# Masks and x stores in the first stage, residuals added by TensorE in PSUM, quantising on ScalarE and VectorE, in a two-layer decoder

## The chip, the cores and the metric

One core of one Trainium2 chip runs the whole program. The metric is the time of one execution on the device, in microseconds. The engines are called TensorE (PE in the profile; PEld is its loading of weights), VectorE (DVE), ScalarE (ACT), GpSimd (POOL) and SyncE (SP, which here only issues DMAs). Each takes its instructions in the order in which they are written, and waits on semaphores.

## The reference, cut to what matters

There are 16 examples of 256 tokens by 128 channels (x) and 64 context rows each. Layer 0 is causal attention with 16 heads of 8 channels, a convolution over three tokens, a second causal attention over the convolved rows, cross attention to the context, and a gated feed-forward part whose activations and weights are rounded to whole numbers of at most 127 steps:

```
def _act_fake_quant(x, clip_factor):
    scale = jax.nn.sigmoid(clip_factor) * jnp.max(jnp.abs(x)) / QMAX
    return jnp.clip(_ste_round(x / scale), -QMAX - 1.0, QMAX) * scale
```

The maximum goes over all 16 examples, once for x and once for the hidden h. So nothing may be quantised before the last example has passed: this cuts the kernel into stages. Layer 1 is a Mamba block (a causal convolution over four tokens, then for 256 channels and 16 states a scan along the tokens, `h = dA * h + bx`), then a decoder block: masked self attention, cross attention and feed-forward, each followed by

```
x = layernorm(x + sublayer(x)) * g + b
```

and at last another feed-forward part with its own norm. The masks are products of a 256 by 256 mask and one row per example, turned into additions of minus 1e9 or so to the scores.

## The kernel before, in words

**Stages.** A loading block; the first stage (all attention of layer 0, 27 steps); a joint that works out the scale of x (`activation_scale(amax_x, 0)`) and loads the second set of weights; the middle stage (gate and up products, SiLU, h); a joint that works out the scale of h (`activation_scale(amax_h, 1)`); the last stage (27 steps: the down product, Mamba, the decoder block, the last feed-forward). Between the blocks stands a barrier of all engines.

**Steps.** In the first and the last stage each step works on up to 12 examples at once, example `s - lag` in unit `lag`. For each engine the order of all units in a step is written out by hand (`on(b3, residual, 1, "mo", x1)`), and so is the PSUM bank of each product (the tables `STEP_A` and `STEP`: name, lag, bank, width; some 70 in the last stage). A product waits until its bank's last reader has signalled `evac`, a reader until `filled`.

**What the change touches.** The middle stage's masks: GpSimd makes two products per example (`products`, L1450 and L1453) and one of the two biases (L1458), ScalarE the other (`masks`, L1416), SP stores them (L1478); the row masks come in one load (L1468), and x goes out in one store (L1469) ahead of the stores of h (L1473). VectorE quantises x (L1347, L1348), multiplies gate and up (L1361) and takes the maximum (L1364); for example b it waits for the store of h of example b - 2. At the end GpSimd multiplies some weights (L1462, L1464).

In the last stage SP loads h (`load_h`, L2429), GpSimd quantises it in two passes over 768 columns (`quantise`, L2374, L2375), ScalarE subtracts the rounding constant (`quantised`, L1880), TensorE multiplies (`down`, L1516). The Mamba part runs per example in eight chunks: GpSimd makes the inputs (L2368), ScalarE the decays (L1874), VectorE scans (L2158) and multiplies by C (L2167), GpSimd folds (L2385), TensorE sums (L1568). The five sub-layers' products `mo`, `o1`, `o3`, `f2` and `g2` come out of `pe_tokens` (L467) and are added by VectorE to the base (`residual`, `added`, L2114) before its statistics (L2103, L2106). Where there is a bias, GpSimd has made base plus bias beforehand (`bias`, L2349, and `bias4`, L2355). GpSimd then makes the reciprocal deviation (`scale`, L2314 to L2317), and ScalarE applies it (`apply`, L1929) from the tile `xs8[k]`.

In the first stage GpSimd zeroes the causal triangle of the weights (`causal`, L1149) and scales norms (L1171 to L1174). SP stores and reloads the queries and keys (L1209, L1213). TensorE begins an example's scores with a mask product (L604) that waits for these loads.

Of the kernel before, what the change touches and what calls it, by code (L numbers as in the profile page):

```python
# [46 lines left out]
LATE = 3  # L47
# [37 lines left out]
OFF2, N2 = offsets(PACK2)  # L85
OFFB, NB = offsets(PACKB)


def plan(stages):

    used, turn, out = {}, {}, {}
    for name, lane, n, ring in stages:
# [26 lines left out]
STEP = [("pr5", 4, 3, 2), ("g2", 8, 6, 1), ("pr6", 4, 3, 2), ("cm0", 5, 1, 2), ("xT1", 3, 0, 1), ("pr7", 4, 6, 2),  # L119
# [11 lines left out]
STEPS = B + 11  # L131
# [24 lines left out]
def program(nc, x, ctx_in, ff_rows, pack1, pack2, packb, x_dram, h_dram, mask_dram, bc_dram, rows_dram, out):  # L156
    stack = ExitStack()
    with stack:
# [96 lines left out]
        hidden = sb("hidden", [128, 1])  # L255
        dA = sb("dA", [128, 2, 2, 2, S])
# [10 lines left out]
        products = [mtmp, yv]  # L267
        ff_all = pT[:, :, :, :].rearrange("p k h s -> p (k h s)").rearrange("p (b s) -> p b s", b=B)
# [74 lines left out]
        mask_used = sems2("mask_used")  # L343
        h_ready = sems2("h_ready")
        h_stored = sems2("h_stored")
        rows_loaded = sem("rows_loaded")
        x_stored = sem("x_stored")
        mask_stored = sems2("mask_stored")
# [13 lines left out]
        hq_rounded = sem("hq_rounded")  # L362
        folded = sem("folded")
# [16 lines left out]
        rest_loaded = stack.enter_context(nc.semaphore("rest_loaded"))  # L380
        all_sems = range(sems[0].num, sems[-1].num + 1)
# [9 lines left out]
        def cb(name, rows=128):  # L391
            at, n = OFFB[name]
            return wb[0:rows, at:at + n]

# [99 lines left out]
        with nc.Block() as block:  # L494
            @block.sync
            def _(sp):
# [4 lines left out]
                sp.dma_start(x_all[:, 4:2 * B, :], xv[:, 4:2 * B, :]).then_inc(rest_loaded, 16)  # L501
                sp.dma_start(w1[:, NA:N1], pack1[:, NA:N1]).then_inc(rest_loaded, 16)
# [3 lines left out]
            def _(eng):  # L506
# [4 lines left out]
                nc.gpsimd.memset(unround[:, :], -ROUND)  # L511
                nc.gpsimd.memset(hidden[:, :], -PADNEG)
# [34 lines left out]

        def live(b):
            return 0 <= b < B
# [17 lines left out]
        with nc.Block() as block:  # L567
            @block.tensor
            def _(pe):
                def transpose_x(b):  # L570
                    if b >= 2:
                        pe.wait_ge(rest_loaded, 32)
                    pe_transpose_x(pe, UA["xT", b], x_all[:, 2 * b:2 * b + 2, :])
# [410 lines left out]
            def _(eng):  # L984
# [84 lines left out]
                def weights(part):  # L1069
# [5 lines left out]
                    if part == 0:  # L1075
                        eng.wait_ge(rest_loaded, 32)
# [63 lines left out]
            def _(eng):  # L1140
# [10 lines left out]

                def bias0(b):
# [185 lines left out]
        with nc.Block() as block:  # L1338
# [53 lines left out]
            def _(eng):  # L1392
# [30 lines left out]
                for b in range(B):  # L1423
# [11 lines left out]
                    if b >= LATE:  # L1435
                        masks(b - LATE)
# [1198 lines left out]
```

## Time and profile before

| | |
|---|---|
| runs shown | 1808.8 us median of 3 (1807.31 to 1809.73) |
| profiled execution | 1809.52 us, its span 1807.8 us |
| busy over the span | TensorE 83%, VectorE 73%, ScalarE 68%, GpSimd 64% |
| granted TensorE clock | 0.91 of full speed |
| DMA | 154.48 MB; weight load of the middle joint 4105 KB, row masks 2048 KB, x store 2048 KB |

Read the program-wide shares with care: they are means over stages of different kinds. The views below cut the span by stage (`PEclk` is the granted clock, 1.00 being 2.4 GHz), then by group of instructions. In a group's row the number after the bar is busy time in us and the mean of one in ns, then the idle time of the engine just before its instructions and who ended most of it. In a timeline a row is its start, its length, the instruction, and in brackets the idle time before it.

### The profile page before, as it was taken

The page shows a single profiled execution, that of the slowest core. Times are in us where ns is not written, and L with a number is a line of the kernel's source. Part 1 is how long each engine was busy: PE and PEld are TensorE (multiplying, and loading weights), DVE is VectorE, ACT ScalarE, POOL GpSimd, SP SyncE. Part 2 cuts the span into 40 slices and gives each one's busy share as a digit, 9 for nine tenths or more (in the row PEclk, how much of TensorE's full clock was granted, in tenths as well). Part 3 has the DMA queues.
Part 4 walks back from the last instruction along what each step waited for, and adds up shares of the span by engine and source line. Part 5 has one row for each costly group of instructions (what it writes and reads, how often), then busy time and mean ns, then how long its engine had stood idle before and what let it go on. Part 6 is the DMA issues. An engine that isn't in the chain of part 4 may idle for free.

```text
span 1807.8 us, 40414 instructions
## 1 busy us (share of the span) xinstructions
PE 1491.9 (83%) x14189; PEld 827.9 (46%) x14189; DVE 1320.7 (73%) x2509; ACT 1229.5 (68%) x2589; POOL 1160.4 (64%) x1559
## 2 busy tenths in 40 slices
PE   4899999999998633247889999999999999988964
PEld 2355555555555322123445455554555455544443
DVE  3467778777776347079889999999998999986431
ACT  1367676676666346366678888898888888885552
POOL 0134334344443218498768899999999999885464
PEclk9699999999999655668889999999999999999886
DMA  3111111111110054243333333342333323230100
GB/s 113 39 41 61 41 50 58 38 50 59 40 50 26 19 227 183 81 138 114 107 106 129 118 107 117 100 144 98 114 114 109 124 92 125 90 126 19 30 18 9
DMA packets 129734, 154.48 MB, mean 85 GB/s; under 512 B 26496, under 2 KB 99328, under 8 KB 129024
## 3 DMA queue, kind: packets, MB, share of 16 engines
q1 hardware_dynamic: 129536, 151.90, 25.9%
q8 instruction: 117, 1.92, 0.4%
q14 instruction: 81, 0.66, 0.1%
HBM read 121.44 MB, written 30.41 MB: 84 GB/s over the span
## 4 chain that ended last, share of the span: by engine, by line
PE 23%; POOL 18%; issue 8%; DVE 6%; ACT 3%; DMA 1%; SPq 0%; POOLq 0%; ACTq 0%; DVEq 0%
POOL x_all L2368 5%; POOL dA L2385 3%; PE banks L1568 3%; POOL rstd L2316 3%; PE banks L467 3%; PE banks L1777 2%; PE banks L1615 2%; DVE mxn L2216 2%; PE banks L1642 2%; DVE banks L2158 2%; PE banks L1662 1%; PE banks L1621 1%; PE banks L1644 1%; DVE x_all L2167 1%; POOL ve L2315 1%
## 5 line engine op out<-in xcount | busy, mean ns | idle before, releaser
L2158 DVE TENSOR_TENSOR_SCAN banks<-banks,x_all 128x512 f32<-128x512 f32 x256 | 306.4, 1215 | 21.2 <-POOL x_all L2368 13.7
L2368 POOL TENSOR_TENSOR x_all<-bc,ug 128x1024 f32<-128x1024 f32 x128 | 301.2, 2358 | 25.1 <-DMA bc<-bc_dram 19.7
L1027 DVE TENSOR_REDUCE mxn<-banks 128x4 bf16<-128x1024 f32 (+1 forms) x192 | 230.1, 1220 | 108.5 <-PE banks L614 55.4
L1874 ACT ACTIVATE banks<-step,aneg 128x255 f32<-128x255 f32 x512 | 221.0, 465 | 0.4
L1149 POOL TENSOR_SCALAR_AFFINE_SELECT bc<-bc 128x512 f32<-128x512 f32 x128 | 82.0, 641 | 198.4 <-ACT bc L898 197.4
L2385 POOL TENSOR_TENSOR dA<-x_all 128x512 f32<-128x512 f32 x128 | 164.4, 1285 | 19.3 <-DVE x_all L2167 12.3
L2167 DVE TENSOR_TENSOR x_all<-banks,bc 128x512 f32<-128x512 f32 x256 | 168.4, 676 | 9.6 <-POOL dA L2385 6.5
L2216 DVE TENSOR_REDUCE mxn<-banks 128x4 bf16<-128x1024 f32 x128 | 152.5, 1216 | 21.6 <-PE banks L1621 21.0
L1149 POOL TENSOR_SCALAR_AFFINE_SELECT pT<-pT 128x512 f32<-128x512 f32 x128 | 81.9, 641 | 128.4 <-ACT pT L898 126.2
L1568 PE MATMUL banks<-dA,weights 128*128 128x512 f32 x256 | 146.3, 660 | 17.3 <-POOL dA L2385 16.1
L2000 ACT ACTIVATE pT<-banks 128x1024 f32<-128x1024 f32 x128 | 129.4, 1023 | 41.8 <-PE banks L1648 40.7
L898 ACT ACTIVATE bc<-banks 128x768 f32<-128x768 f32 x128 | 101.8, 812 | 27.1 <-PE banks L647 27.0
L898 ACT ACTIVATE pT<-banks 128x768 f32<-128x768 f32 x128 | 100.1, 811 | 26.4 <-PE banks L647 26.2
L1615 PE MATMUL banks<-biases,wb 128*128 128x512 bf16 x256 | 79.8, 394 | 31.2 <-ACT kT L1858 18.1
L2316 POOL TENSOR_TENSOR rstd<-ve,mhalf 128x2 f32<-128x2 f32 x128 | 90.9, 710 | 10.7
L1642 PE MATMUL banks<-biases,wb 128*128 128x512 bf16 x256 | 78.5, 389 | 14.6 <-DVE x_all L2167 5.1
L643 PE MATMUL banks<-nmT,wb 32*128 32x384 bf16 x512 | 76.3, 336 | 5.5 <-ACT pT L898 2.7
L1777 PE MATMUL banks<-kT,weights 128*128 128x256 f32 x256 | 75.4, 423 | 2.7 <-ACT kT L1858 2.1
L2103 DVE BATCH_NORM_STATS2 st<-xs 128x6 f32<-128x128 f32 x256 | 61.7, 283 | 19.7 <-POOL xs L2342 16.4
L912 ACT ACTIVATE kT<-banks 128x512 f32<-128x512 f32 x64 | 38.5, 601 | 45.3 <-PE banks L665 44.6
L1662 PE MATMUL banks<-pT,va 128*9 128x256 f32 x1024 | 65.9, 387 | 0.4 <-DVE mxn L2225 0.4
L2114 DVE TENSOR_TENSOR xs<-banks,xb 128x256 f32<-128x256 f32 x64 | 26.5, 414 | 52.9 <-PE banks L467 52.6
(318 smaller groups left out, 3806.1 us busy)
## 6 DMA issues: line engine op xcount, KB each, us to landing
bc<-bc_dram SPq DMA_DIRECT2D x128, 512.0 KB, 4.4
qks<-rows_dram SPq DMA_DIRECT2D x300, 64.0 KB, 2.4
rows_dram<-hl SPq DMA_DIRECT2D x32, 256.0 KB, 2.4
dA<-rows_dram SPq DMA_DIRECT2D x128, 64.0 KB, 2.4
h_dram<-bc SPq DMA_DIRECT2D x16, 384.0 KB, 2.3
hin<-h_dram SPq DMA_DIRECT2D x16, 384.0 KB, 3.1
weights<-in_pack_dram SPq DMA_DIRECT2D x1, 4105.0 KB, 12.7
rows_dram<-hin SPq DMA_DIRECT2D x32, 128.0 KB, 1.8
```

Source lines behind the costliest of these rows:

```text
L898: done(act(weights_of(t, k)[:, :, 0:384], double(u)[:, :, 0:384], ACT.Exp, scale=ISQ), evac, u)
L1027: done(reduce_(rows[:, :, at:at + n], double(u).rearrange("p j (g s) -> p j g s", g=n), AX_X, ALU.max, negate=True), evac, u)
L1149: nc.gpsimd.affine_select(p, p, [[0, 2], [0, 2], [1, 128]], ALU.is_ge, no_weight, base=0, channel_multiplier=-1).then_inc(masked["ab".inde ...
L1568: mm(three(bank(u), 2), ident, folds[g % 2], start=(c == 0), stop=False, skip_group_check=True).then_inc(sum_done, 1)
L1874: last = act(states(u)[:, n, 1:S], step[b % 2][:, e, 1:S], ACT.Exp, scale=aneg[:, at:at + 1])
L2000: done(act(pT[:, n % SLOTS, :, :], double(u), ACT.Exp, scale=ISQ), evac, u)
L2158: nc.vector.tensor_tensor_scan(h, h, bx[:, g % 2, 512 * e:512 * e + 512], 0.0, ALU.mult, ALU.add).then_inc(scan_done, 1)
L2167: done(tt(pr[:, g % 2, e, :, :], states(u), bc[:, g % SLOTS, 2:4, :], ALU.mult), evac, u)
L2216: done(reduce_(dst, double(u).rearrange("p j (g s) -> p j g s", g=2), AX_X, ALU.max, negate=True), evac, u)
L2316: settle(gtt(rstd8[k][:, :], ve8[k][:, :], mhalf[:, :], ALU.pow))
L2368: gtt(bx[:, g % 2, :].rearrange("p (e n s) -> p e n s", e=2, n=2), bc[:, g % SLOTS, 0:2, :].unsqueeze(1).broadcast_to([128, 2, 2, S]), ug[ ...
L2385: gtt(folds[g % 2], pr[:, g % 2, :, 0, :], pr[:, g % 2, :, 1, :], ALU.add).then_inc(folded, 1)
```

## The change

In the first stage GpSimd makes both mask biases (`masks`, lag 9), SP stores them (lag 11) and x (lag 10), and x, the rest of the weights, the masks and the row masks are loaded in pieces during its steps. The middle stage keeps only x, gate, up and h; SP there also loads h and x of example 0 for the last stage, and VectorE quantises this h in the joint. In the last stage ScalarE scales h and adds the rounding constant, VectorE clips, ScalarE subtracts; the sums for `mo`, `o1`, `f2` and `g2` are started in PSUM by a product of the base with the identity and, except for `mo`, a one-row product with the bias; VectorE takes its statistics from PSUM, and ScalarE applies the norm from PSUM and frees the bank then. `o3` stays as it was. The order of all engines and the banks of the last stage are new, with 26 steps.

```diff
+                def masks(b):
+                    k = b % 2
+                    if b == 0:
+                        eng.wait_ge(rest_loaded, 32)
+                        settle(gts(mkt, mkt, PADNEG, None, ALU.mult))
+                    eng.wait_ge(rest_loaded, 16 * (3 + b // 4))
+                    if b > 0:
+                        eng.wait_ge(mask_made[0], b)
+                    settle(gtt(mtmp[:, :, :], mk, ff_of(b, 1).broadcast_to([128, 2, S]), ALU.mult))
+                    if b >= 2:
+                        eng.wait_ge(mask_stored[k], 16 * (b // 2))
+                    gts(biases[k][:, 0, :, :], mtmp[:, :, :], -1.0, PADNEG, ALU.add, ALU.mult).then_inc(mask_made[0], 1)
+                    for kb in (0, 1):
+                        last = gts(biases[k][:, 1, kb, :], mkt[:, kb, :], fft[:, b, kb:kb + 1], -PADNEG, ALU.mult, ALU.add)
+                    last.then_inc(mask_made[1], 1)
...
                     on(b6, bias1)
                     on(b3, bias0)
+                    on(b9, masks)
...
                     on(b1, load_keys)
+                    if 1 <= s < 6:
+                        load_x(s - 1)
+                    if 6 <= s < 11:
+                        load_rest(s - 6)
+                    if s == 15:
+                        load_rest(5)
+                    on(b10, store_x)
+                    on(b11, store_masks)
...
-                        sp.dma_start(w1[:, 128:N2], pack2[:, 128:N2]).then_inc(pack2_loaded, 16)
+                        sp.dma_start(w1[:, 128:NM], pack2[:, 128:NM]).then_inc(pack2_loaded, 16)
...
                         ts(dsc[:, :], dsc[:, :], ssc[:, 2:3], None, ALU.mult)
+                        eng.wait_ge(first_loaded, 16)
+                        settle(ts(hin[:, :], hin[:, :], ssc[:, 3:4], QMAX, ALU.mult, ALU.min))
+                        settle(ts(hin[:, :], hin[:, :], -QMAX - 1.0, ROUND, ALU.max, ALU.add))
+                        ts(hqm[:, :, :].rearrange("p t s -> p (t s)"), hin[:, :], ROUND, None, ALU.subtract)
...
-                sp.dma_start(ff_all, ff_rows).then_inc(rows_loaded, 16)
-                sp.dma_start(x_dram, x_all[:, :, :].rearrange("p a c -> p (a c)")).then_inc(x_stored, 16)
...
+                    wait_free(pe, u)
+                    mm(three(r[:, 0:2 * D], 2), ident, base[:, :, :], start=True, stop=False, skip_group_check=True)
+                    if row is not None:
+                        mm(three(r[:, 0:2 * D], 2), one[0:1, :], c2(row, 1).unsqueeze(1).broadcast_to([1, 2, D]),
+                           start=False, stop=False, skip_group_check=True)
+                    for blk in (0, 1):
+                        for t in range(n):
+                            last = mm(r[:, 128 * blk:128 * blk + 128], lhs(t, blk), w(t), start=False,
+                                      stop=(blk == 1 and t == n - 1), skip_group_check=True)
+                    done(last, filled, u)
...
+                def scaled_h(b):
+                    if b == 0:
+                        return
+                    eng.wait_ge(h_loaded, 16 * b)
+                    act(hin[:, :], hin[:, :], ACT.Identity, bias=toround[:, 0:1], scale=ssc[:, 3:4]).then_inc(h_scaled, 1)
...
+                    src = three(bank(UC[SUMS[k], b])[:, 0:2 * D], 2) if k in SUMS else xs8[k]
                     for blk in (0, 1):
-                        last = act(dst[:, blk, :], xs8[k][:, blk, :], ACT.Identity, bias=nmr8[k][:, blk:blk + 1],
+                        last = act(dst[:, blk, :], src[:, blk, :], ACT.Identity, bias=nmr8[k][:, blk:blk + 1],
...
+                def sum_in_psum(b, k):
+                    u = UC[SUMS[k], b]
+                    if b > 0:
+                        wait_applied(eng, b - 1, k)
+                    wait_filled(eng, u)
+                    stats(k, three(bank(u)[:, 0:2 * D], 2))
...
+                def quantise(b):
+                    if b == 0:
+                        return
+                    eng.wait_ge(h_scaled, b)
+                    ts(hin[:, :], hin[:, :], ROUND + QMAX, ROUND - QMAX - 1.0, ALU.min, ALU.max).then_inc(hq_rounded, 1)
...
-                def quantise(b):
-                    eng.wait_ge(h_loaded, 16 * (b + 1))
-                    settle(gts(hin[:, :], hin[:, :], ssc[:, 3:4], QMAX, ALU.mult, ALU.min))
-                    gts(hin[:, :], hin[:, :], -QMAX - 1.0, ROUND, ALU.max, ALU.add).then_inc(hq_rounded, 1)
```

The rest of the diff is the order and the banks. GpSimd's `bias` for `o1` and `f2` and `bias4` are gone; `load_h` and `load_x` load nothing for example 0.

## Rows read from the trace of the kernel before

**Rows 1.** Busy time by stage; for each engine us and count, then clock, DMA.
```profile
11.50:641.70 630.20, 562.52 (x7344) 309.42 (x7344) 410.53 (x795) 377.19 (x656) 225.80 (x417) 0.94 0.15 44
641.70:730.70 89.00, 29.50 (x140) 19.25 (x140) 51.47 (x104) 45.36 (x105) 53.53 (x88) 0.52 0.54 213
...
765.50:1179.00 413.50, 350.76 (x2411) 186.35 (x2412) 369.08 (x605) 326.36 (x745) 360.38 (x340) 0.91 0.36 118
1179.00:1584.30 405.30, 373.48 (x2935) 208.38 (x2934) 370.90 (x695) 348.78 (x799) 380.88 (x456) 1.00 0.35 112
1584.30:1807.80 223.50, 165.06 (x1326) 97.28 (x1324) 109.85 (x282) 117.81 (x265) 125.94 (x237) 0.86 0.12 37
```

**Rows 2.** The same view of one full step (PE, PEld, DVE, ACT, POOL).
```profile
1236.80:1294.70 57.90, 53.31 (x421) 29.82 (x420) 52.98 (x101) 49.87 (x115) 54.95 (x66) 1.00 0.37 115
```

**Rows 3.** Groups of instructions of GpSimd, five steps, 1236.8 to 1526.4.
```profile
L2368 POOL TENSOR_TENSOR x_all<-bc,ug 128x1024 f32<-128x1024 f32 x40 | 94.1, 2357 | 0.4 <-DMA bc<-bc_dram 0.4
...
L2375 POOL TENSOR_SCALAR hin<-hin 128x768 f32<-128x768 f32 x6 | 16.8, 2792 | 0.5
L2374 POOL TENSOR_SCALAR hin<-hin,ssc 128x768 f32<-128x768 f32 x5 | 14.3, 2865 | 0.5
...
L2349 POOL TENSOR_TENSOR xb<-xa,weights 128x256 f32<-128x256 f32 x10 | 6.4, 641 | 0.0
```

**Rows 4.** The same of VectorE.
```profile
L2158 DVE TENSOR_TENSOR_SCAN banks<-banks,x_all 128x512 f32<-128x512 f32 x80 | 95.8, 1215 | 5.4 <-POOL x_all L2368 4.9
L2167 DVE TENSOR_TENSOR x_all<-banks,bc 128x512 f32<-128x512 f32 x80 | 52.8, 676 | 4.5 <-POOL dA L2385 3.8
L2216 DVE TENSOR_REDUCE mxn<-banks 128x4 bf16<-128x1024 f32 x41 | 48.9, 1216 | 4.5 <-PE banks L1621 4.5
...
L2114 DVE TENSOR_TENSOR xs<-banks,xb 128x256 f32<-128x256 f32 x20 | 8.2, 410 | 0.9 <-PE banks L467 0.9
...
L2137 DVE TENSOR_TENSOR banks<-banks,dsc 128x256 f32<-128x256 f32 x5 | 2.2, 433 | 2.7 <-PE banks L1516 2.7
L2114 DVE TENSOR_TENSOR xs<-banks,xin 128x256 f32<-128x256 f32 x5 | 2.1, 425 | 2.5 <-PE banks L467 2.5
```

**Rows 5.** Timeline of VectorE in the middle stage.
```profile
647.65 0.35 DVE L1347 TENSOR_SCALAR xs<-x_all,ssc 128x256 f32<-128x256 f32 x1
...
668.88 1.26 DVE L1361 SCALAR_TENSOR_TENSOR bc<-banks,gsx,bc 128x256 f32<-128x256 f32 x3 [13.53 <-DMA h_dram<-bc]
...
671.63 1.26 DVE L1361 SCALAR_TENSOR_TENSOR bc<-banks,gsx,bc 128x256 f32<-128x256 f32 x3
...
673.80 0.82 DVE L1347 TENSOR_SCALAR xs<-x_all,ssc 128x256 f32<-128x256 f32 x1
```

**Rows 6.** Timeline of GpSimd, the last operation of the middle stage.
```profile
728.15 1.22 POOL L1464 TENSOR_SCALAR dA<-weights 128x128 f32<-128x128 f32 x2
```

**Rows 7.** DMA issues: count, KB each, us from issue to landing.
```profile
weights<-in_pack_dram SPq DMA_DIRECT2D x1, 4105.0 KB, 12.7
mask_dram<-biases SPq DMA_DIRECT2D x16, 256.0 KB, 2.6
```

**Rows 8.** Groups of ScalarE in the five steps.
```profile
L1880 ACT ACTIVATE hqm<-hin,unround 128x768 bf16<-128x768 f32 x5 | 4.8, 962 | 0.0
```

**Rows 9.** Timeline, the first product of the last stage.
```profile
743.66 0.82 PE L1516 MATMUL banks<-wdT,hqm 128*128 128x128 bf16 x6 [12.22 <-ACT hqm L1880]
```

**Rows 10.** The same of TensorE; an fp32 matmul shows as two rows.
```profile
L1530 PE MATMUL banks<-xTm,weights 128*128 128x256 f32 x80 | 18.1, 379 | 0.0
```

**Rows 11.** First stage: GpSimd's wait before L1171; TensorE's before L604.
```profile
  DVE mv L1066: 22.4, 10
...
350.80 0.52 PE L604 MATMUL banks<-wb 128*128 128x512 bf16 x1 [0.67 <-DMA qks<-rows_dram]
```

**Rows 12.** Timeline of one `mo`: VectorE's sum, and ScalarE's apply of its norm.
```profile
1251.40 0.43 DVE L2114 TENSOR_TENSOR xs<-banks,xin 128x256 f32<-128x256 f32 x1 [0.51 <-PE banks L467]
...
1257.51 0.87 ACT L1929 ACTIVATE x<-xs,nmr,rstd 128x128 f32<-128x128 f32 x2
```

More of the change, by code:

```diff
@@ L46 @@
 TAPS = 4
-LATE = 3
 SLOTS = 4
@@ L255, in program @@
         hidden = sb("hidden", [128, 1])
+        toround = sb("toround", [128, 1])
+        one = sb("one", [128, 128])
         dA = sb("dA", [128, 2, 2, 2, S])
@@ L1407, in transposed @@
                     done(act(xqT[b % 2], bank(u).bitcast(BF16)[:, 0:S], ACT.Identity), evac, u)
-                def masks(b):
-                    k, n = b % 2, b // 2
-                    if n > 0:
-                        eng.wait_ge(mask_stored[k], 16 * n)
-                    eng.wait_ge(mask_made[0], b + 1)
-                    act(biases[k][:, 0, :, :], products[0][:, :, :], ACT.Identity, bias=hidden[:, 0:1], scale=PADNEG
-                        ).then_inc(mask_used[0], 1)
                 rounded(0)
@@ L1491, in wait_evacs, with wait_applied @@
                 wait_evac(eng, UC[name, b])
+        SUMS = {1: "mo", 2: "o1", 4: "f2", 6: "g2"}
+        def wait_applied(eng, b, k):
+            if k in SUMS:
+                wait_evac(eng, UC[SUMS[k], b])
+            else:
+                eng.wait_ge((applied if k in applied else normed)[k], b + 1)
         def wait_before(eng, b, name):
@@ L1779, in ffn_in, with ffn_out @@
                     done(last, filled, u)
-                def ffn_out(b, uf, uo, w, src):
+                def ffn_out(b, uf, uo, w, src, k=None, base=None, row=None):
                     wait_evacs(pe, b, f"{uf}0", f"{uf}1")
+                    if base is not None:
+                        pe.wait_ge(normed[k], b + 1)
                     tokens(b, uo, lambda t, blk: src[:, t, 128 * blk:128 * blk + 128],
-                           lambda t: three(c2(w), 4)[:, t, :], n=4)
+                           lambda t: three(c2(w), 4)[:, t, :], 4, base, row)
@@ L1786, in _ @@
                 for s in range(STEPS):
-                    b0, b1, b2, b3, b4, b5, b6, b7, b8, b9, b10, b11 = (s - lag for lag in range(12))
+                    b0, b1, b2, b3, b4, b5, b6, b7, b8, b9, b10 = (s - lag for lag in range(11))
+                    on(b8, ffn_in, "xT4", "g1", "e1", 1, xT4)
+                    on(b3, state_sum, 6)
+                    on(b6, cross_transpose_outputs)
+                    on(b4, pairs, 0)
+                    on(b4, pairs, 1)
+                    on(b3, state_sum, 7)
@@ L2038, in _ @@
                 for s in range(STEPS):
-                    b0, b1, b2, b3, b4, b5, b6, b7, b8, b9, b10, b11 = (s - lag for lag in range(12))
+                    b0, b1, b2, b3, b4, b5, b6, b7, b8, b9, b10 = (s - lag for lag in range(11))
+                    on(b3, decays, 7, 1)
+                    on(b5, cross_highs)
+                    on(b4, maxima_out, 0, "nm1", "pr7")
+                    on(b2, decays, 0, 0)
+                    on(b0, scaled_h)
+                    on(b8, relus, "g1", 1, "be1x", hf2, "g2")
@@ L2242, in _ @@
                 for s in range(STEPS):
-                    b0, b1, b2, b3, b4, b5, b6, b7, b8, b9, b10, b11 = (s - lag for lag in range(12))
+                    b0, b1, b2, b3, b4, b5, b6, b7, b8, b9, b10 = (s - lag for lag in range(11))
+                    on(b3, scan, 6, 0)
+                    on(b3, product, 6, 0)
+                    on(b4, maxima, 0)
+                    on(b4, maxima, 1)
+                    on(b4, maxima, 2)
+                    on(b3, scan, 6, 1)
+                    on(b4, maxima, 3)
@@ L2244, in _ @@
+                    on(b3, product, 6, 1)
                     on(b4, maxima, 4)
                     on(b4, maxima, 5)
+                    on(b4, maxima, 6)
+                    on(b3, scan, 7, 0)
                     on(b2, step_sizes)
-                    on(b4, maxima, 6)
+                    on(b4, maxima, 7)
+                    on(b3, product, 7, 0)
+                    on(b3, scan, 7, 1)
                     on(b6, cross_normalise)
-                    on(b4, maxima, 7)
-                    on(b3, scan, 7, 1)
@@ L2258, in _ @@
+                    on(b7, sum_of_norms, 5)
+                    on(b2, scan, 1, 1)
                     on(b6, added, 3, "o3", xb2, xb_done[2])
-                    on(b2, scan, 1, 0)
-                    on(b3, residual, 1, "mo", x1)
-                    on(b2, product, 1, 0)
-                    on(b2, scan, 1, 1)
+                    on(b2, product, 1, 1)
                     on(b1, down)
+                    on(b8, sum_in_psum, 6)
+                    on(b0, quantise)
                     on(b2, scan, 2, 0)
-                    on(b8, added, 6, "g2", [xb4], xb_done[4])
@@ L2387, in _ @@
                 for s in range(STEPS):
-                    b0, b1, b2, b3, b4, b5, b6, b7, b8, b9, b10, b11 = (s - lag for lag in range(12))
+                    b0, b1, b2, b3, b4, b5, b6, b7, b8, b9, b10 = (s - lag for lag in range(11))
+                    on(b7, scale, 4)
+                    on(b5, shape2)
+                    on(b3, fold, 5)
+                    on(b3, inputs, 7)
+                    on(b3, fold, 6)
+                    on(b7, sum4)
+                    on(b2, increments)
+                    on(b2, inputs, 0)
+                    on(b3, fold, 7)
+                    on(b2, inputs, 1)
                     on(b2, inputs, 2)
-                    on(b7, sum4)
                     on(b2, fold, 0)
                     on(b3, scale, 1)
+                    on(b7, scale, 5)
+                    on(b5, bias, 2, xb2, [x3], c2("bo2"))
                     on(b6, scale, 3)
```

389 lines of the change are left out of this document (189 added, 200 removed), and 22 rows, old and new, of the table STEP.

## The prediction, made before the changed kernel ran

> **What bounds the kernel now.** I read the busy shares by stage first, because one program-wide share would mix stages with different limits. There are three working stages with short joints between them [rows 1]: the first takes 630.2 us, the middle one with its joint 89.0 us, and the last one 765.5 to 1807.8 us. In the last stage four engines are near their limit at once, in the first TensorE alone, in the middle none.
>
> Then one pass of the last stage, all of it at TensorE's full clock of 2.4 GHz (granted 1.00) [rows 2]: a step is 57.9 us, with GpSimd busy 54.95, TensorE 53.31, VectorE 52.98, ScalarE 49.87. The groups of instructions tell which of them sets the step. GpSimd's largest group stood idle 0.4 us in five steps for a DMA, and its other groups for nothing another engine does; what is missing to 57.9 are gaps of under 0.1 us between its own instructions [rows 3]. VectorE waited for GpSimd or TensorE 5.4, 4.5 and 4.5 us in five steps in its three largest groups [rows 4]. So GpSimd is the bound, with no slack, and the others have 3 to 8 us left per step.
>
> The middle stage is different. Its unit takes 2.75 us (668.88 to 671.63) while GpSimd doesn't work, and the VectorE operation that reads x takes 0.82 us instead of 0.35 once GpSimd's mask products run beside it [rows 5]. Before that VectorE stood still 13.53 us for the first store of h, which queued behind three transfers of 2 to 4 MB. And the stage ends not with h but with GpSimd: its last operation is at 728.15 plus 1.22 [rows 6].
>
> **The change part by part.** All sums are made against the profiled execution: 1809.5 us, its span 1807.8 and 1.7 around it. That is 0.7 above the median of the runs shown, 1808.8.
>
> *Middle stage.* Masks, the 2 MB load of the mask rows and the 2 MB store of x leave it. Ahead of the first h store only the weight load remains, without the 1056 columns (528 KB) of masks. In all 4624 KB leave the queue; the weight load went at 4105 KB in 12.7 us [rows 7], 323 KB a us, so they are worth 14.3 us, slightly more than the wait of 13.53: it goes, but for 1 us that I leave, since transfers side by side may have been faster than this one. Unit 2's sums then start at 668.88 - 12.53 = 656.35, and 14 units of 2.75 us from there end at 694.9, less 0.6 since the last two have no x to quantise; with 0.5 for GpSimd's weight products beside them and 2.6 for the last store to land [rows 7], 697.4. Before, the end was GpSimd's at 729.4 [rows 6]. Saved: 32 us. It is at least 27 (3.1 us a unit) and at most 34 (no wait, no 0.5).
>
> *Joint to the last stage.* Before, h of example 0 is loaded, goes through two GpSimd operations of 2.87 and 2.79 us [rows 3] and one of ScalarE of 0.96 [rows 8], and the first product starts at 743.66, 13 us after the joint began at 730.7 [rows 1, 9]. Now it lies in SBUF already and VectorE does three tensor-scalar operations over 768 columns before the barrier. 256 columns took 0.35 us without GpSimd beside them [rows 5]; 768 take between that and three times that, 1.05; I take 0.65, because part of 0.35 is fixed. The load, the two passes and ScalarE's, 13 us less what the joint keeps: its first operations and the barrier, 3 us. So 13.0 - 3.0 - 2.0 = 8 us are saved (6.5 to 9).
>
> *Last stage, GpSimd.* It loses quantising, 2.87 + 2.79, and three of its four bias sums of 0.64 [rows 3]: 7.6 us, with gaps 8. It falls to 49.9 of 57.9 and is no longer the bound.
>
> *VectorE.* Its waits in the six groups shown are 20.5 us in five steps [rows 4], 4.1 a step; so it is occupied for 53.8. Four residual sums of 0.41 go: -1.65; their statistics now read PSUM, where the scan and the maxima work already, so I charge nothing. It gains one tensor-scalar over 768 columns, 0.65 by the estimate above. It may also have to wait until GpSimd's running operation ends: in the middle stage 0.35 became 0.82 beside operations of 0.64. Here those beside it take up to 2.36 [rows 3], so the price is between 0 and 2.4; I take 1.0, nearer to the 0.5 seen. Result: 53.8, between 52.8 and 55.2.
>
> By the Trainium skill (VectorE: DVE Perf Modes, Mode 2×_2P) an fp32 tensor-scalar from SBUF handles two elements a cycle on both read ports, and its GPSIMD Engine Reference (Specifications) has the two engines contend for the SBUF interfaces when VectorE is in such a mode. By that rule VectorE takes more than it gives in the quantising, which speaks against the change; the 0.35 that became 0.82 agrees.
>
> *ScalarE.* It gains one pass over 768 columns; the nearest row takes 0.96 [rows 8]: 49.9 + 1.0 = 50.9 busy, below VectorE. The eight applies of a norm stay, half of them now from PSUM.
>
> *TensorE.* Four sums start with a matmul of the base against the identity (256 columns, fp32), three add a one-row matmul for the bias, also 256 columns: seven more. The 40 convolution matmuls of this shape took 18.1 us [rows 10], 0.45 each: +3.2. Busy goes to 56.5. Matmul ends are modelled and overlap the next matmul, so the true occupation is below that.
>
> The Trainium skill (Perfetto Trace Analysis, Identifying the Most-Contended Engine) says that the busy share of matmuls is no good measure of TensorE's headroom, the share of weight loads a better one. That one is 29.82 of 57.90 here [rows 2], 52%; by it TensorE isn't the next bound, by the busy sum it is, at 56.5.
>
> So the step's floor is VectorE's 53.8, with ScalarE 3 and GpSimd 4 us below it. Before, the order reached its bound exactly, but with more slack elsewhere; so I take 0.8 above the floor, 54.6, which is 3.3 less than now. Seven steps at full load (1179.0 to 1584.3 [rows 1]): 23 us. In the eight earlier ones (413.5 us, 51.7 each) GpSimd was busy 87% and VectorE 89%, so less: 15. After 1584.3 two steps are still loaded and the rest is one chain through the last example, in which the base matmul replaces a VectorE sum of the same length: 5. Together 43; at the bounds 0 and 68. The load of h sits elsewhere in SP's queue and waits for a quantising two steps old; I charge nothing, and 3 us a step if it should be late.
>
> *First stage.* GpSimd gets one mask group per step: a product of 512 columns (half of the 2.36 for 1024 [rows 3]), one tensor-scalar of 512 and two of 256. The nearest rows for these are 0.61 for 128 columns [rows 6] and 2.87 for 768 [rows 3]: 1 us each, and 4.2 in all. It stands at the end of the list, where GpSimd had 2.2 us of idleness (22.4 in ten waits [rows 11]); the other 2.0 delay the next scaling and three causal selections. GpSimd is busy for 225.80 of 630.20 us here [rows 1], so it catches up before the next example's selections; the delay hides unless TensorE wants one of these three at once. SP's queue gets two 256 KB stores per step between the load of keys and that of queries: two more issues, 0.8 us. TensorE waited 0.67 us for just this load in one of the steps [rows 11], so it is near the path, though in most steps it came in time. I charge 0.4 a step: 6 us (0 to 32: all of the 2.0 in 16 steps). At its end the last x store, as long as that of a mask, 2.6 us [rows 7], must land before the barrier: 2.5 us.
>
> Sum: 6 + 2.5 - 32 - 8 - 43 = -74.5; 1809.5 - 74.5 = 1735.0, less 0.7 **1734 us**.
>
> **The rivals.**
> *TensorE (or the order) takes over in the last stage.* For it: 56.5 busy plus a part of the waits that are there now is 57.9 again. Against it: the modelled ends. Then only the first lightly loaded step gains, 5 us: 1809.5 - 31.5 - 5 = 1773.
> *The first stage feels the masks in full.* The 2.0 us reach TensorE through the selections in each of 16 steps: 32 instead of 6, 1760. Against it: the idle time behind them.
> *All goes well.* No cost in the first stage, no lock in the last, VectorE at 53.3: 62 instead of 43 and 0 instead of 6, 1709.
> *Slower: the sums hold their PSUM banks.* Now a bank is free when VectorE has taken the sum (1251.40 + 0.43); after the change it is held until ScalarE has applied the scaling, in this order at 1257.51 + 0.87 [rows 12]: 6.5 us longer, four times per step, with eight banks that some 70 units share. If each hold stops TensorE's queue for s us, the step is 56.5 + 4s; slower than before from a step of 60.0 on (31.5 us won elsewhere over 15 steps), that is s = 0.9. At 1.5: 62.5, 1809.5 - 31.5 + 15 x 4.6 = 1847. Against it: that is 26 bank-us in 8 x 57.9 = 463.
>
> **How the numbers follow.** Forecast 0.52, TensorE 0.22, masks in full 0.10, all well 0.08, banks 0.08. The range leaves out the lowest 5 and the dearest 14 in 100: 1705 to 1782. Faster by over 0.2% (what a measurement of this kernel can tell, 3.6 us): the first four except where two of them meet, 0.89; within 0.2%: 0.02; slower: 0.09.
>
> **What would show it.** Middle: VectorE's wait for the h store near 1 us, units of 2.75, no GpSimd work but the weight products, the stage with its first joint 57 us instead of 89. Joint: the first product some 4 us after VectorE's last scale. Last stage: steps of 54 to 55.5 with VectorE all but gapless and GpSimd idle for 5 us or more; if TensorE is gapless at 57 or more, the first rival; if TensorE waits for an evacuation by ScalarE's apply, the last. First stage: 630 us grown by under 15, and TensorE's wait for the queries' load no longer. I would be wrong above all if the last stage's step didn't fall below 57.

## The result, and the profile after

The changed kernel takes 1856.1 us (median of four, 1850.4 to 1864.9), the kernel before 1808.1: a ratio of 1.029, 95% interval [1.026, 1.033]. Slower by 2.9%, where 1734 us had been forecast. The profiled execution took 1850.4, its span 1848.7.

The same view by stage as [rows 1]: first stage, middle stage with its joint, two parts of the last stage, its end; and then one full step, which answers to [rows 2]. Columns: stretch, its length, then busy time and count of TensorE, weight loads, VectorE, ScalarE, GpSimd, the granted clock of TensorE, DMA share, GB/s.

```profile
11.50:667.30 655.80, 573.42 (x7342) 313.80 (x7342) 410.17 (x796) 376.74 (x657) 267.89 (x482) 0.92 0.19 58
667.30:724.50 57.20, 29.56 (x140) 19.11 (x140) 44.89 (x104) 37.98 (x89) 4.55 (x8) 0.53 0.48 184
751.90:1134.10 382.20, 315.20 (x2048) 161.68 (x2048) 318.18 (x498) 281.98 (x643) 267.05 (x262) 0.91 0.35 112
1134.10:1616.50 482.40, 462.59 (x3467) 259.12 (x3465) 414.95 (x769) 401.75 (x919) 381.88 (x481) 1.00 0.34 107
1616.50:1848.70 232.20, 182.84 (x1377) 106.00 (x1375) 102.15 (x265) 115.64 (x260) 114.44 (x215) 0.90 0.12 34
1254.81:1315.18 60.37, 57.85 (x436) 32.41 (x434) 51.92 (x98) 50.43 (x116) 47.76 (x61) 1.00 0.34 109
```

Where the 40.9 us of span went, stage by stage: the first stage grew from 630.2 to 655.8 (+25.6); the middle one fell from 89.0 to 57.2 (-31.8); the joint, up to the first step sizes of the last stage, fell from 34.8 to 27.4 us (-7.4); the 15 steps grew from 818.8 to 864.6 (+45.8) and the end from 223.5 to 232.2 (+8.7). In a full step TensorE is busy for 57.85 of 60.37 us instead of 53.31 of 57.90. GpSimd went from 54.95 to 47.76, and got nothing for it.

The page's fourth part says the same in one line: the chain that ended last, by engine, first of before, then of after:

```profile
PE 23%; POOL 18%; issue 8%; DVE 6%; ACT 3%; DMA 1%; SPq 0%; POOLq 0%; ACTq 0%; DVEq 0%
```
```profile
PE 37%; ACT 9%; DVE 7%; issue 5%; POOL 1%; SPq 1%; DMA 1%; ACTq 0%; DVEq 0%; POOLq 0%
```

Who waits for whom in four steps of the last stage (engine, line and tile that waited, for which; us in total, times, longest):

```profile
POOL dA L2481 <- PE banks L1642: 19.1, 8, 4.0
ACT pT L2091 <- PE banks L1723: 18.6, 16, 2.1
DVE st L2195 <- PE banks L1578: 13.9, 12, 1.4
```

All three other engines wait for TensorE. In [rows 3] the largest group of GpSimd waited 0.4 us in five steps.

Where the bias row stands in TensorE's queue, timeline of one of the three (start, us, then what; first matmuls, then the weight loads of the same three):

```profile
1274.42 0.65 PE L1572 MATMUL banks<-x,weights 128*128 128x256 f32 x2
1275.00 0.69 PE L1574 MATMUL banks<-weights,one 1*128 1x256 f32 x2
1275.62 2.05 PE L1578 MATMUL banks<-weights 128*128 128x128 f32 x16
```
```profile
1275.00 0.29 PEld L1574 LDWEIGHTS banks<-weights,one 1*128 1x128 f32 x2 [0.33 <-issue]
1275.62 1.86 PEld L1578 LDWEIGHTS banks<-weights 128*128 128x128 f32 x16 [0.33 <-issue]
```

The base takes 0.58 us from start to start, the one-row matmul after it 0.62: a contraction over one partition costs as much as one over 128. And each time the loader of weights stands still for 0.33 us ahead of the row and again ahead of the products behind it.

In the first stage, three groups of waits, 150 to 600 us:

```profile
POOL biases L1181 <- DMA mask_dram<-biases: 22.7, 7, 7.3
PEld banks L617 <- DMA qks<-rows_dram: 10.4, 9, 3.3
PE banks L617 <- DMA qks<-rows_dram: 8.1, 6, 3.1
```

GpSimd waits for the store of the mask two examples back, and TensorE waits for queries and keys (8.1 us, against 2.0 before in the same stretch), whose loads now stand behind the stores of x and masks in SP's queue.

### The profile page after: what moved, and what is told of

Its sections match the earlier page's. It is cut to its first block, busy times and chain, and to the rows that moved or that the text cites. A ratio compares the mean times of both kernels' runs of the same rounds, so it can differ in the third digit from the quotient of the medians.

```text
span 1848.7 us, 40637 instructions
## 1 busy us (share of the span) xinstructions
PE 1576.1 (85%) x14413; PEld 868.2 (47%) x14413; DVE 1301.5 (70%) x2463; ACT 1229.2 (66%) x2587; POOL 1038.6 (56%) x1466
## 4 chain that ended last, share of the span: by engine, by line
PE 37%; ACT 9%; DVE 7%; issue 5%; POOL 1%; SPq 1%; DMA 1%; ACTq 0%; DVEq 0%; POOLq 0%
PE banks L1578 5%; PE banks L1642 4%; PE banks L1717 3%; DVE banks L2264 3%; PE banks L1604 2%; PE banks L1737 2%; PE banks L1853 2%; PE banks L1572 2%; PE banks L1719 2%; PE banks L1690 2%; PE banks L1574 2%; PE banks L1723 1%; DVE mxn L2322 1%; PE banks L1696 1%; PE banks L465 1%
## 5 line engine op out<-in xcount | busy, mean ns | idle before, releaser
L2264 DVE TENSOR_TENSOR_SCAN banks<-banks,x_all 128x512 f32<-128x512 f32 x256 | 308.4, 1216 | 12.7 <-ACT banks L1952 8.8
L1642 PE MATMUL banks<-dA,weights 128*128 128x512 f32 x256 | 141.6, 639 | 7.3 <-POOL dA L2481 7.3
L2421 POOL TENSOR_SCALAR nmr<-mv 128x2 f32<-128x2 f32 x128 | 31.9, 249 | 171.3 <-DVE mv L2198 167.3
L2195 DVE BATCH_NORM_STATS2 st<-banks 128x6 f32<-128x128 f32 x128 | 31.4, 287 | 100.1 <-PE banks L1578 100.1
L617 PE MATMUL banks<-wb 128*128 128x512 bf16 x128 | 45.9, 446 | 25.3 <-DMA qks<-rows_dram 22.5
```

Of the source, the lines that this page charges most:

```text
L1642: mm(three(bank(u), 2), ident, folds[g % 2], start=(c == 0), stop=False, skip_group_check=True).then_inc(sum_done, 1)
L2264: nc.vector.tensor_tensor_scan(h, h, bx[:, g % 2, 512 * e:512 * e + 512], 0.0, ALU.mult, ALU.add).then_inc(scan_done, 1)
```

## The experiments

The stages are apart by barriers, so each can be exchanged alone. "Steady step" is the mean of the last eight steps, between the additions that give the step sizes. Each ratio is to runs of the kernel before on the same chip.

**1. Old last stage.** First stage, middle stage and joints of the change, last stage of before:

```diff
-STEP = [("g11", 8, 2, 1), ("cT3", 6, 3, 1), ...
+STEP = [("pr5", 4, 3, 2), ("g2", 8, 6, 1), ...   # and all five engines' lists of before
```

> First stage, middle stage and joints of the changed kernel, last stage of the kernel before (its order, banks, GpSimd quantising, residual sums on VectorE); example 0 is quantised ahead of the last stage as in the changed kernel. If the cost of the change lies in the last stage alone (steps 60.4 instead of 57.9, drain 232.2 instead of 223.5), this kernel has 57.9 per step and takes 1850.4 - 45.8 - 8.7 = 1796 us, ratio to before 0.993. If instead what the first stage now leaves behind (DMA queue, clock, SBUF layout) slows the last stage, the step stays near 60 and the time near 1840.

Measured 1791.1 us, ratio 0.994 [0.991, 0.998]; steady step 57.9. So the cost lies in the last stage, and the rest of the change is a small gain. (From the first step sizes to the end it takes 1034.8 us here and 1042.3 in the kernel before: the same last stage differs by 7 us with what stands ahead of it.)

**2. Quantising split alone.** In that kernel, quantising leaves GpSimd, the one edit of the last stage that the forecast relied on most:

```diff
+                    on(b0, scaled_h)            # ScalarE, ahead of cross_exps 0
+                    on(b0, quantise)            # VectorE, ahead of scan 5, 1
-                    on(b0, quantise)            # GpSimd
```

> As the run with the old last stage, and in it one thing of the change alone: quantising goes from GpSimd (two operations, 5.7 us a step) to ScalarE, VectorE, ScalarE, at idle places of the old order. Theory GpSimd (the prediction's): the old step was GpSimd's, so it falls to VectorE's 54 to 55.5, time 1796 - 15 x 2.9 = 1752. Theory TensorE: TensorE's true occupation without the added matmuls is about 60.4 - 4.1 = 56.3, so the step can't fall below that: 56.3 to 57, time about 1775. Theory order: 57.9 was set by the order as a whole, the step stays within 0.3 and the time at 1796.

Measured 1801.6 us, 0.9995 [0.996, 1.003] to before; steady step 57.6. One step of each kernel, the old last stage first:

```profile
1217.96:1275.61 57.65, 53.35 (x421) 29.71 (x420) 52.98 (x100) 49.74 (x115) 54.69 (x66) 1.00 0.38 125
```
```profile
1192.58:1250.09 57.51, 53.61 (x421) 29.74 (x420) 53.42 (x101) 50.59 (x116) 49.42 (x63) 1.00 0.35 115
```

GpSimd falls from 54.69 to 49.42 and the step by 0.14 in these two, by 0.4 in the mean of eight. The old step was not GpSimd's alone. That the queue had no gap was true, and said nothing of what would happen when it got one. In the time of the run the split gained nothing and may have cost: 1801.6 us against 1791.1, with overlapping ranges, and in the two profiles 1044.7 us against 1034.8 from the first step sizes to the end, the loss lying in the third to sixth step (13.5 us more), before all units are at work.

**3. The added matmuls.** From the changed kernel, first the three bias rows are left out, then all seven added matmuls; order, banks and waits stay.

```diff
-                    if row is not None:
+                    if False:                   # no rows
-                    if base is None:
+                    if True:                    # no rows and no bases
```

> The changed kernel without the three one-row matmuls that add biases in PSUM (the biases bo1, bff2, be2x are left out of the computation). Theory TensorE: the six rows of the profile take 1.87 us a step from start to start, so the step falls from 60.4 to 58.5 and the time by 15 x 1.87 = 28, to 1822. Theory order or banks (sums hold PSUM banks until ScalarE's apply): the step stays at 60 or above, time above 1842.

> The changed kernel without all seven added matmuls (four residual bases and three bias rows are left out of the computation); order, banks and every wait stay. Theory TensorE: 4.1 us a step go, step 60.4 to 56.3, time down by about 62 to 1788. Theory order or banks: step 59.5 or above, time above 1835. Something between tells how much of the added 2.5 us is the order's.

Measured 1815.8 us (ratio to before 1.007 [1.004, 1.011]) and 1809.8 (1.005 [1.001, 1.009]). One steady step without rows, and one without any of the seven:

```profile
1243.42:1301.32 57.90, 55.43 (x430) 31.80 (x428) 52.01 (x98) 50.34 (x116) 47.67 (x61) 1.00 0.35 116
```
```profile
1186.89:1243.91 57.02, 53.81 (x422) 30.27 (x420) 52.05 (x97) 50.29 (x116) 47.74 (x61) 1.00 0.33 110
```

Without rows the step falls from 60.37 to 57.90, by 2.47, and TensorE's busy time by 2.42: while the rows are there, TensorE sets the step one for one. That is 0.82 us a row, not the 0.62 from start to start: base and products beside it get shorter too (2.27 to 1.99 and 5.41 to 5.09 us a step, summed from start to start). The four bases then take 1.62 us of busy time, 0.41 each, but the step falls by 0.88 only; something else holds most steps at 57.0 (mean of the last eight 57.3). From the first step sizes to the end, the last stage takes 1096.8 us with everything, 1056.6 without rows (-40), 1049.0 without any (-8 more), 1042.3 in the kernel before: the three one-row matmuls are three quarters of what the last stage lost. Held PSUM banks are not what made the steady step longer: without rows all four sums are still kept until the apply, and the step is that of before; and in the changed kernel TensorE's only wait for an apply of a norm is that of its weight loads for `xin`, 0.9 us a step, the same 0.9 without rows. Whether the held banks have a part in the 57.0 no run shows. The 7 us that are left of the loss (14 to 20 against the old last stage in experiments 1 and 5, which took 1034.8 and 1028.5) lie in the first steps. The split is the likely larger part: in the old order it alone lengthened the last stage by 9.9 us (experiment 2) and by 14.4, 12.4 and 25.3 us in the three pairs of experiment 4; each time the third to sixth step took 9 to 15 us more. There is one profile of each kernel, and why these steps grow stays open. The new order and the held banks aren't separated.

**4. Which loop holds the old step?** Four cuts in the old last stage. Six of the eight convolution matmuls left out, without and with the quantising split:

```diff
-                        for k in range(TAPS):
+                        for k in range(1):
```

> The kernel with the old last stage, and in that stage six of the eight convolution matmuls left out (three of four taps are left out of the computation): TensorE loses 2.6 us a step (12 of the 16 rows that take 3.46), everything else stays. Theory two bounds of one length (GpSimd's full queue and TensorE's chain each give about 57.8): the step stays within 0.4 of 57.8, since GpSimd is still full. Theory TensorE alone: the step falls by 2.6 to 55.2. Theory of another chain (VectorE, ScalarE): it stays, and stays in the next run too.

> The same cut of TensorE (2.6 us a step) in the kernel whose only change in the last stage is the quantising split, which frees GpSimd by 5.7 us a step and alone left the step at 57.7. Theory two bounds: now both are relieved and the step falls to about 55.2 (VectorE, 53.5 busy, is next). Theory TensorE alone: 55.2 here and also in the run before. Theory of another chain: 57.7 in both.

Both got slower: 1803.1 us (1.001 [0.998, 1.005]) and 1823.8 (1.011 [1.004, 1.019]), steady steps 59.2 and 59.5. A step of the first:

```profile
1110.81:1170.64 59.83, 53.48 (x406) 27.77 (x408) 53.22 (x100) 49.84 (x115) 55.51 (x67) 0.94 0.34 107
```

12 weight loads fewer than the 420 of before, and yet TensorE is busy for 53.48 us: the granted clock is 0.94 instead of 1.00. The work taken out became idle time, and TensorE ran part of the step at the lower of its two levels (1.2 instead of 2.4 GHz). The theories aren't told apart by these two.

So the chain of waits of the kernel before was read inside one step (start, us, what):

```profile
1276.83 1.24 POOL dA L2385
...
1279.54 0.21 POOL nmr L2317
...
1280.25 0.48 ACT xa L1929
1280.79 0.80 ACT banks L1874 x2
1281.59 0.31 ACT kT L1858
...
1282.14 0.59 PE banks L1615 x2
...
1293.95 1.06 PE banks L1777 x4
...
1302.16 1.28 POOL dA L2385
```

The chain runs in GpSimd until 1279.8, goes over ScalarE to TensorE, stays there until 1300 and comes back at 1302. GpSimd's quantising lies in the half that the chain spends elsewhere:

```profile
1289.39 2.87 POOL L2374 TENSOR_SCALAR hin<-hin,ssc 128x768 f32<-128x768 f32 x1
1292.34 2.79 POOL L2375 TENSOR_SCALAR hin<-hin 128x768 f32<-128x768 f32 x1
```

That was to be read before the forecast: in the steps between 1120 and 1410 us quantising isn't on the chain once. In two of the three after them it is, in pieces of the chain like this one:

```profile
1463.31 2.86 POOL hin L2374
```

So the chain that ended last goes now through quantising and now around it, as it would with two loops of nearly one length. Two further cuts were placed on the chain: GpSimd's four multiplications by a norm's gain, and one of two matmuls of each `e1` projection (both with experiment 5's first stage).

```diff
-                    settle(gtt(dst[:, :, :], dst[:, :, :], gain...., ALU.mult))
```
```diff
-                    for g in (0, 1):
+                    for g in ((0, 1) if w == "ff1" else (0,)):
```

> The kernel with the stores moved and the old last stage; there GpSimd leaves out the multiplication by the gain of a norm, four operations of 0.6 us a step (gains are left out of the computation). Three of the four stand in the chain of waits of the kernel before (L2321 at 1251.8, 1264.0 and 1268.9). Theory chain: 2.4 us less GpSimd work, of which 1.8 on the chain, shorten the step from 57.65 to about 55.9 - where 5.7 us of GpSimd work off the chain gave nothing. Theory GpSimd's load: the same or more, 55.3. Theory TensorE or DMA: it stays at 57.6.

> The same base, and in the last stage one of the two matmuls left out of each e1 projection (L1777 of the kernel before, 1.06 us twice a step, both on the chain of waits at 1293.95 and 1297.63): 1.06 us a step less TensorE work, on the chain (half of that projection is left out of the computation). Theory chain: the step falls from 57.65 by up to 1.06, to 56.6, though 2.6 us of TensorE work off the chain gave nothing. Theory GpSimd's load: stays at 57.6. If TensorE's granted clock falls below 1.00 in the steps, the step grows instead.

Measured 1752.4 us with the gain cut (0.973 [0.970, 0.975]; steady step 56.6, uneven, 55.6 to 57.6) and 1763.6 with the projection cut (0.979 [0.977, 0.981]; steady step 57.7, not moved). Uncut that kernel has 57.8. GpSimd work on the chain is worth something, 1.2 us a step for 2.4, where 5.7 off the chain were worth 0.4. TensorE work on it was worth nothing with GpSimd as full as before: one step of the projection cut,

```profile
1142.50:1200.12 57.62, 52.05 (x414) 29.01 (x415) 52.95 (x100) 49.67 (x115) 54.66 (x66) 1.00 0.33 103
```

That suggested two loops of one length, one all in GpSimd and one in GpSimd and TensorE. The split added to either cut should then show it:

> Stores moved, old last stage, quantising split (GpSimd less by 5.7 us, off the mixed chain) and also the half e1 projections left out of the computation (TensorE less by 1.06 us, on the mixed chain). Each alone left the step at 57.6 to 57.7. Theory two loops of one length (one all in GpSimd, one half in GpSimd and half in TensorE): both are shorter now, the step falls to 56.6. Theory of another loop (the row loads by DMA, ScalarE's order): the step stays at 57.6.

> Stores moved, old last stage, quantising split, and the four gain multiplications of GpSimd left out of the computation (2.4 us, 1.8 of them on the mixed chain). The gain cut alone gave steps of 55.6 to 57.6, uneven. Theory two loops: the mixed loop falls to 55.8 and the GpSimd loop is far below, so steps are 55.8 or the next bound (VectorE with 53.5). Theory of another loop: no better than the gain cut alone, 56.4 in the mean.

Measured 1773.1 us (0.984 [0.978, 0.991]) and 1773.7 (0.985 [0.979, 0.990]); steady steps 57.9, between 56.6 and 59.7, and 57.1, between 56.1 and 59.0. Single steps reach the 56.6 of the theory, the mean doesn't:

```profile
1206.36:1266.08 59.72, 53.89 (x414) 29.09 (x415) 53.67 (x101) 50.97 (x116) 49.48 (x63) 0.97 0.37 120
```

Added to either cut, the split made the step no shorter (57.7 to 57.9, 56.6 to 57.1) and the ratio larger. In the step shown the granted clock is 0.97; the two before it, 58.4 and 58.0 us long, had 1.00. So two loops alone don't account for the mean; what else holds it stays open. Another loop of nearly the same length, GpSimd's waits for the row loads (5.7 us in four steps with both cuts of GpSimd), what the split added to ScalarE and VectorE, and the clock are candidates that no run separates.

**5. The first stage.** With the old last stage, so that one kernel might beat both. First all stores and late loads behind the queries' loads (the loads and the store of x thereby one step later); then instead only the wait for the mask store taken away, by storing one example earlier at the old place.

```diff
                     on(b2, load_queries)
+                    if 2 <= s < 7:
+                        load_x(s - 2)
+                    ...
+                    on(b11, store_x)
+                    on(b11, store_masks)
                     on(b5, store_cross)
```
```diff
-                    on(b11, store_masks)        # old place
+                    on(b10, store_masks)
```

> The kernel with the old last stage (1.1 us of a step's masks wait for their store, TensorE waits for the queries behind the stores); in the first stage the stores of masks and x and the late loads stand right behind the loads of the queries instead of ahead of them, the masks' store thereby one example newer. Theory DMA and waits (SP's queue and the wait for a mask's store cause most of the first stage's growth): GpSimd's 2.2 us wait for the store (7.3 once) and TensorE's 10 us of waits for queries and keys go, the first stage shortens by 10 to 20 us. Theory GpSimd's work (3.4 us of mask operations ahead of the scaling and the selections): it shortens by less than 5.

> The kernel with the old last stage; in the first stage all transfers stay where the change put them (ahead of the queries' loads), but the masks' store takes an example one step newer, so that GpSimd no longer waits for it (2.2 us a step, 7.3 once). Theory wait: this alone gives most of the 28 us that moving the stores gave, first stage about 645. Theory queue: TensorE still waits for queries and keys behind the stores, first stage stays at 660 or above.

Measured 1755.3 us, ratio 0.975 [0.969, 0.981], and 1786.7, 0.992 [0.989, 0.994]. The first stage of each, moved stores first:

```profile
11.50:640.00 628.50, 550.15 (x7311) 308.32 (x7342) 410.26 (x796) 376.68 (x657) 267.63 (x482) 0.93 0.20 61
```
```profile
11.50:672.00 660.50, 569.18 (x7312) 315.95 (x7342) 409.93 (x796) 376.47 (x657) 267.87 (x482) 0.91 0.19 58
```

And their waits of TensorE for queries and keys, in the same order:

```profile
PE banks L617 <- DMA qks<-rows_dram: 0.9, 2, 0.5
```
```profile
PE banks L617 <- DMA qks<-rows_dram: 13.6, 10, 4.1
```

GpSimd's wait, the largest in the list of the result, was harmless: without it nothing is gained. The place in the queue is the cause: with it go 12.7 of the 13.6 us of waits, and TensorE's busy time falls by 19 us for the same matmuls, with the granted clock at 0.93 instead of 0.91. It isn't the scatter of one profile: with the stores at the old place the stage ended between 667.3 and 688.0 us in eight kernels, with them moved between 639.9 and 650.5 in seven. GpSimd's mask work, 42 us more than before, is in all of them and costs nothing that can be seen but at the end of the stage.

Masks two examples earlier, for the end of the stage (`on(b7, masks)`, `on(b9, store_masks)`), and before that the masks moved in GpSimd's list behind the second scaling:

> As the run before, and the mask operations moved in GpSimd's list behind the second scaling, where it stood still 4.4 us, and one example earlier; x is loaded just before it is needed. Theory GpSimd's work: this one shortens the first stage by another 5 to 10 us, and its end by 5 (masks no longer last), total about 1770. Theory DMA and waits: only the end, 5 us, comes on top of the run before.

> As the run with the stores moved, and each mask made two examples earlier (at the same place of GpSimd's list), x loaded just before it is needed. Theory: the masks of the last examples no longer stand behind the last scaling, so from the last pass to the joint it takes 30 us instead of 35, first stage about 635, total about 1750. Rival: the end is set by the last store of x, and nothing is gained, or the earlier weight loads cost it at the start.

Measured 1768.2 us (0.979 [0.973, 0.985]) and 1762.3 (0.977 [0.973, 0.981]): neither better than the simpler one. The stretch from VectorE's `step<-banks,bks` of the last example to the joint did fall from 34.8 to 31.0 us in the second, against 28.4 before; that is less than what the same operation of the first example varies by from run to run (114.9 to 123.8 us for one and the same first stage).

Last, the move in the changed kernel itself, and the best kernel again:

> The changed kernel, last stage and all, with only the first stage's stores and late loads moved behind the loads of the queries. The stages are apart by barriers, so the gain of the first stage should be the same as with the old last stage, 18 to 28 us: 1850 - 22 = 1828, last stage with steps of 60.4. If the first stage's gain depended on something else in that kernel, it stays at 1845 or more.

> The same kernel as the one with the stores moved and the old last stage, timed again for a narrower interval: first stage 640 to 650, steps of 57.6, ratio to before 0.975 to 0.98. Nothing but the timing is at stake.

Measured 1828.5 us, 1.015 [1.011, 1.020], steady step 60.3: as expected, the gain is the first stage's own, whatever follows it (it ends at 646.2 instead of 667.3). And 1762.0, 0.977 [0.973, 0.981]: the first and middle stage of the change with the stores moved, on the old last stage, beats both kernels: 2.3% below the kernel before, and 0.977 / 1.029 = 0.949 of the changed one.

## Why the prediction was wrong, point by point

- *Middle stage, -32:* measured -31.8. VectorE's wait for the h store shrank from 13.5 to 2.0 us, and the unit takes 2.75 us. *Joint, -8:* measured -7.4; VectorE's three operations took 0.61, 0.56 and 0.56.
- *Last stage, "GpSimd is the bound, with no slack":* this step failed first. It rested on [rows 3], a queue without gaps. The split alone (experiment 2) moved the step by 0.4 us instead of 3.3. A gapless engine is one loop; the chain of waits through a step showed another of nearly the same length in which quantising had no part. The 43 us hung on this; the last stage lost 54.5 instead.
- *TensorE, seven matmuls of 0.45:* second failure, and the one that turned the sign. The four bases took 0.41 of busy time each, near the estimate. The three rows took 0.82: [rows 10] shows matmuls in a run of their own shape, and the price of standing between others was left out. Busy rose by 4.54 instead of 3.2; the seven make 4.04 of it (57.85 less 53.81).
- *"The true occupation is below that":* wrong the other way. TensorE held 57.85 busy plus 2.5 us in which it waited or issued. The plain busy sum had pointed the right way, and the prediction set it aside. By the Trainium skill (Perfetto Trace Analysis, Identifying the Most-Contended Engine) TensorE's headroom is to be judged by the share of peak arithmetic it reaches and by the weight-load share. The latter was 52% before and is 54% now (32.41 of 60.37), with TensorE the bound, so here the measurement speaks against going by it.
- *VectorE's price of quantising, 0.65 + 1.0 for waiting on GpSimd:* the operation took 0.53 us, so the price was 1.1 too high (what GpSimd paid is in the last section). Statistics from PSUM cost nothing: 286 ns against 283 from SBUF. ScalarE's pass took 1.02, as estimated.
- *First stage, +8.5:* measured +25.6. The queue of stores was named and charged 0.4 us a step from one row of [rows 11]; TensorE's waits for it came to 8.1 us in 450 instead of 2.0. TensorE's busy time, which had no term, rose by 10.9 us for the same matmuls (562.5 to 573.4, the granted clock 0.92 instead of 0.94). The masks of the last examples added to the end, too: 7.3 us instead of 2.5.
- *The rivals:* "TensorE takes over" had the mechanism, at 57.9 a step; at 60.4 it was slower, not faster, because its price used the same 0.45. "The sums hold their PSUM banks" had the sign and nearly the time (1847), but not the mechanism that the runs showed: that it came near was luck.

## What to carry to other kernels

Before relieving the busiest engine, follow the chain of waits through one full step and see whether the work to be moved lies on it; work off the chain was worth next to nothing here however full its engine was, and moving it to two other engines cost more than it gave. Where four engines are over 85% busy, price what is added to each as if it were the bound, at its cost between neighbours of another shape, and add the busy times plainly. Transfers that nobody waits for belong in a queue's idle place, behind the loads that TensorE waits for.

## What the runs showed of the hardware

- A one-row fp32 matmul of 256 columns takes 0.62 us from start to start, the 128-row one before it 0.58; with its effect on its neighbours the row costs 0.82. By the Trainium skill (TensorE: Matmul & The Clock Gate, LDWEIGHTS) the time of a weight load depends on columns and not on the contraction dimension. The 182 ns for one row and 190 ns for 128 rows of this trace agree, as the two groups show:

```profile
L1574 PEld LDWEIGHTS banks<-weights,one 1*128 1x128 f32 x24 | 3.5, 182 | 4.0 <-issue 4.0
L1572 PEld LDWEIGHTS banks<-x,weights 128*128 128x128 f32 x14 | 2.1, 190 | 0.4
```

- Taking 2.6 us of matmuls out of a step made it 1.3 us longer, with the granted clock at 0.94 to 0.97 instead of 1.00. In the first stage 13.6 us of waits for loads stood beside 19 us of longer matmuls (granted clock 0.91 instead of 0.93); that the waits caused the longer matmuls is argued, not shown.
- VectorE's quantising operation took 0.53 us in each full step. GpSimd paid for the overlap: its operation that began beside it took 0.44 us, where its group's mean is 0.25, in all seven full steps of the changed kernel:

```profile
1278.48 0.53 DVE L2228 TENSOR_SCALAR hin<-hin 128x768 f32<-128x768 f32 x1
1278.65 0.44 POOL L2421 TENSOR_SCALAR nmr<-mv 128x2 f32<-128x2 f32 x1 [1.24 <-DVE mv L2198]
```

- One and the same first stage had a granted clock of 0.89 and 0.95 in its two halves in one run, 0.86 and 0.92 in another and 0.94 and 0.96 in a third, and ended at 668, 688 and 667 us. So a difference of less than 20 us between two single profiles shows little there by itself.
